# Sums of weighted rows moved one slot back in a software-pipelined graph-attention kernel

## The edit

- `sums` of a group runs one slot later on TensorE (group s - 1 in slot s), and now ahead of `terms` instead of behind it. `add` runs one slot later on VectorE (group s - 2 in slot s). The wait of `sums` on `added` and the two banks stay as they are.
- The rests and third pieces have rings of four buffers instead of two, and their waits on `g_mm` are looser by two.
- `fetch` is issued one slot later.
- `terms` loads the tile numbers of its own two groups, in place of all eight at the head of the body.
- To make room, `ones` and the layer's small weights move into the arena, and `head_max` writes its unused elementwise output over the mask that it has read.

```diff
 def terms(m, n, u):                                   # TensorE
-    (tiles were loaded by load_tiles(head_tile, m), eight, at the head of one())
+    tiles = nc.values_load_multi_w_load_instructions(
+        head_tile[:, bass.ds(m * CH + 2 * n, 2)], engines=[mybir.EngineType.PE], ...)[1]
...
                     for s in range(CH):               # TensorE, one()
...
+                        lag, n = (3, s - 1) if s else (4, CH - 1)
+                        if at.valid(lag):
+                            sums(m - lag, n, at.turn(lag), at.ring(lag))
                         if p and s % 2 == 0 and at.valid(0):
-                            terms(m, s // 2, u, tiles)
-                        if at.valid(3):
-                            sums(m - 3, s, at.turn(3), at.ring(3))
+                            terms(m, s // 2, u)
                         if s == 4 and at.valid(2):
...
                             to_edges(*at.chunk(2))
...
-                        lag, n = (3, s - 1) if s else (4, CH - 1)       # VectorE, add
+                        lag, n = (3, s - 2) if s > 1 else (4, CH - 2 + s)
...
-                    at_least(dve, g_mm, GB + grp - 1 if not first(m, 1) or n > 1 else 0)   # rests
+                    at_least(dve, g_mm, GB + grp - 3 if not first(m, 1) or n > 3 else 0)
...
-                    at_least(pool, g_mm, GB + CH * m + n - 1 if not first(m, 1) or n > 1 else 0)   # third
+                    at_least(pool, g_mm, GB + CH * m + n - 3 if not first(m, 1) or n > 3 else 0)
...
-                        if s and at.valid(0):                            # GpSimd, fetch
-                            fetch(m + 1, s - 1, (u + 1) % RING)
-                        elif s == 0 and not first(m, 1) and not last(m, CHUNKS + 1):
-                            fetch(m, CH - 1, u)
+                        if s > 1 and at.valid(0):
+                            fetch(m + 1, s - 2, (u + 1) % RING)
+                        elif s < 2 and not first(m, 1) and not last(m, CHUNKS + 1):
+                            fetch(m, CH - 2 + s, u)
```

More of the change, by code:

```diff
@@ L118, in build @@
         group_no = sb("group_no", [P, BLOCKS])
-        ones = sb("ones", [P, P])
         pick = sb("pick", [3 * CH, CH * P], BF16)
@@ L124, in build @@
         small_max = sb("small_max", [P, NT])[:]
[L125 to L129, removed]
         ab = sb("ab", [D + 1, 2 * RELS])
@@ L180, in build @@
         A_REST = A_HOT + 4 * R * P
-        A_THIRD = A_REST + 2 * R * W0
-        A_JUNK = A_THIRD + 2 * R * W0 // 2
-        A_SEL = A_JUNK + R * P // 2
+        A_THIRD = A_REST + 4 * R * W0
+        A_JUNK = A_THIRD + 4 * R * W0 // 2
+        A_SEL = A_JUNK
         A_TOH = A_SEL + CCOLS * RELS
@@ L251, in build @@
         edge_oh = ring(A_HOT, 4, R * P, BF16)
-        row_rest = ring(A_REST, 2, R * W0)
-        row_third = ring(A_THIRD, 2, R * W0 // 2, BF16)
+        row_rest = ring(A_REST, 4, R * W0)
+        row_third = ring(A_THIRD, 4, R * W0 // 2, BF16)
         def upper(view):
             return view.bitcast(BF16).rearrange("p (n two) -> p n two", two=2)[:, :, 1]
-        junk_max = part(A_JUNK, R * P // 2, BF16)
         head_sel = part(A_SEL, CCOLS * RELS)
@@ L264, in build @@
         p_r = [part(A_PF + (2 + n) * TAB * 2 * RELS, TAB * 2 * RELS) for n in range(2)]
-        A_KEEP = A_IDX - 2 * P - P - GROUP * P // 2 - 3 * NT // 2
+        A_WTS = A_TMP + NT * D
+        fcw_sb = part(A_WTS, 2 * D)[0:D, :]
+        fcwb = part(A_WTS + 2 * D, D + 1)[0:D, :]
+        fcwa = part(A_WTS + 3 * D + 1, D + 1)[0:D, :]
+        rel_sb = part(A_WTS + 4 * D + 2, D)[0:RELS, :]
+        relT = part(A_WTS + 5 * D + 2, RELS)[0:D, :]
+        assert A_WTS + 5 * D + 2 + RELS <= A_OI
+        A_KEEP = A_IDX - 2 * P - P - GROUP * P // 2 - 3 * NT // 2 - P
         earlier2 = part(A_KEEP, 2 * P)
@@ L272, in build @@
         zeros_bf = part(A_KEEP + 3 * P + GROUP * P // 2, 3 * NT // 2, BF16)
+        ones = part(A_KEEP + 3 * P + GROUP * P // 2 + 3 * NT // 2, P)
         at, stop = 0, A_KEEP
@@ L492, in _ @@
             sp.dma_start(params[:, 1:2], eps_d[:].unsqueeze(0).to_broadcast([P, 1])).then_inc(loaded, 16)
-            sp.dma_start(fcw_sb[:], fcw_d).then_inc(loaded, 16)
+            sp.dma_start(fcw_sb, fcw_d).then_inc(loaded, 16)
             sp.dma_start(fcwb[:, D:D + 1], fcb_d[:].unsqueeze(1)).then_inc(loaded, 16)
-            sp.dma_start(rel_sb[:], rel_d).then_inc(loaded, 16)
+            sp.dma_start(rel_sb, rel_d).then_inc(loaded, 16)
             def load_x(n_ready):
@@ L656, in _ @@
                                  pattern=[[1, P]], channel_multiplier=-1))
-            link(g.memset(ones[:], 1.0))
+            link(g.memset(ones, 1.0))
             link(g.memset(zeros_bf, 0.0))
@@ L700, in third @@
                 def third(m, n):
-                    at_least(pool, g_mm, GB + CH * m + n - 1 if not first(m, 1) or n > 1 else 0)
+                    at_least(pool, g_mm, GB + CH * m + n - 3 if not first(m, 1) or n > 3 else 0)
                     pool.wait_ge(rest_ready, GB + CH * m + n + 1)
-                    g.tensor_tensor(row_third[n % 2], row_rest[n % 2], upper(row_rest[n % 2]),
+                    g.tensor_tensor(row_third[n % 4], row_rest[n % 4], upper(row_rest[n % 4]),
                                     ALU.subtract).then_inc(third_ready, 1)
@@ L1000, in _ @@
             ask()
-            link(v.tensor_copy(relT[:], banks[7][0:D, 0:RELS]))
+            link(v.tensor_copy(relT, banks[7][0:D, 0:RELS]))
             ask()
@@ L1387, in head_max @@
                     dve.sem_inc(dve_begun, 1)
-                    v.tensor_tensor_reduce(out=junk_max, in0=banks[2 + n % 2][:, 0:R * P], in1=mask[n % 4], scale=1.0,
+                    v.tensor_tensor_reduce(out=mask[n % 4], in0=banks[2 + n % 2][:, 0:R * P], in1=mask[n % 4], scale=1.0,
                                            scalar=2 * NEG, op0=ALU.add, op1=ALU.max,
@@ L1444, in rests @@
                     dve.wait_ge(weighed, GB + grp + 1)
-                    at_least(dve, g_mm, GB + grp - 1 if not first(m, 1) or n > 1 else 0)
+                    at_least(dve, g_mm, GB + grp - 3 if not first(m, 1) or n > 3 else 0)
                     rows = gin[u * CH + n][:, 0:R * W0]
-                    v.tensor_tensor(row_rest[n % 2], rows, upper(rows), ALU.subtract).then_inc(rest_ready, 1)
+                    v.tensor_tensor(row_rest[n % 4], rows, upper(rows), ALU.subtract).then_inc(rest_ready, 1)
                 def tile_of(m, n):
@@ L1516, in head_phase @@
                 ring_loop(dve, one, 3)
-                add(CHUNKS - 1, CH - 1, (CHUNKS - 1) % RING, tile_of(CHUNKS - 1, CH - 1))
+                for n in (CH - 2, CH - 1):
+                    add(CHUNKS - 1, n, (CHUNKS - 1) % RING, tile_of(CHUNKS - 1, n))
                 dve.wait_ge(added, GB + QG)
@@ L1637, in run @@
                 ins.then_inc(from_pe, 1)
-            run([("T", banks[7][0:D, 0:RELS], rel_sb[:], identity[0:RELS, 0:RELS])])
-            run([("M", banks[7][0:D + 1, 0:RELS], fcwb[:], relT[:]),
-                 ("M", banks[7][0:D + 1, RELS:2 * RELS], fcwa[:], relT[:])])
+            run([("T", banks[7][0:D, 0:RELS], rel_sb, identity[0:RELS, 0:RELS])])
+            run([("M", banks[7][0:D + 1, 0:RELS], fcwb, relT),
+                 ("M", banks[7][0:D + 1, RELS:2 * RELS], fcwa, relT)])
             count = banks[6][:, 0:NT]
@@ L1657, in _ @@
                      skip_group_check=True).then_inc(hist_mm, 1)
-            run([("M", banks[7][:, 0:NT], ones[:], q_f),
+            run([("M", banks[7][:, 0:NT], ones, q_f),
                  ("M", banks[7][:, P:P + NT], lower_of, q_f)])
@@ L1782, in head_phase, with terms @@
                 GB, CB, RB = QG * p, CHUNKS * p, CHUNKS // RING * p
-                def terms(m, n, u, tiles):
+                def terms(m, n, u):
+                    tiles = nc.values_load_multi_w_load_instructions(
+                        head_tile[:, bass.ds(m * CH + 2 * n, 2)], engines=[mybir.EngineType.PE], min_val=0, max_val=NT - 1,
+                        skip_runtime_bounds_check_because="at most the last tile when made")[1]
                     zb = QG // 2 * (p - 1)
@@ L1791, in terms @@
                                                head_oh[u][:, (gr * R + r) * P:(gr * R + r + 1) * P],
-                                               php[:, bass.ds(tiles[gr] * (3 * RELS) + k * RELS, RELS)],
+                                               php[:, bass.ds(tiles[gr % 2] * (3 * RELS) + k * RELS, RELS)],
                                                start=k == 0, stop=k == 2)
@@ L1844, in sums @@
                         row = slice(r * W0, (r + 1) * W0)
-                        cuts = (upper(gin[u * CH + n][:, row]), upper(row_rest[n % 2][:, row]), row_third[n % 2][:, row])
+                        cuts = (upper(gin[u * CH + n][:, row]), upper(row_rest[n % 4][:, row]), row_third[n % 4][:, row])
                         for k, cut in enumerate(cuts):
@@ L1853, in one @@
                     at = Places(m, i, u)
```

(3 more changed lines are left out.)

## What the kernel has to compute

```python
# layer 0
amax = segment_max(alpha, row_f); ex = exp(alpha - amax[row_f])
a = ex / (segment_sum(ex, row_f)[row_f] + EPS_SOFTMAX)
out = segment_sum(a[:, None] * xn[col_f], row_f)
# layer 1, two hops
a_input = concatenate([emb[head], emb[tail]], axis=-1)
h = a_input @ fc_w.T + fc_b
e = sum(h * rel_e, axis=-1); e = where(e > 0, e, LEAKY_SLOPE * e)
m = segment_max(e, head); ex = exp(e - m[head])
w = ex / segment_sum(ex, head)[head]
agg_emb = segment_sum(emb[tail] * w[:, None], head) + emb
```

## Baseline

| what | value |
|---|---|
| time, median of 3 (lowest to highest) | 17,693.07 us (17,686.61 to 17,699.57) |
| time of the profiled execution | 17,672.13 us |
| its span | 17,670.2 us |
| busy: TensorE, weight loads, VectorE, ScalarE, GpSimd | 66%, 52%, 71%, 51%, 52% |
| 7000 to 9000 us (head phase of pass 0): TensorE, VectorE busy | 1147.55, 1624.23 us |
| 11300 to 13300 us (head phase of pass 1): TensorE, VectorE busy | 1432.75, 1530.32 us |
| granted TensorE clock in these two stretches | 0.50, 0.51 of full speed |

### One profiled run, no edit

How to read it: one execution, slowest core, us unless ns; L and a number is a source line. 1 busy time by engine, 2 the same in 40 slices (tenths; PEclk the granted TensorE clock), 3 DMA queues, 4 the chain that set the end, 5 groups by cost and what they waited for, 6 DMA issues and landing times.

```text
span 17670.2 us, 484246 instructions
## 1 busy us (share of the span) xinstructions
PE 11587.6 (66%) x137166; PEld 9227.4 (52%) x137167; DVE 12564.8 (71%) x42970; ACT 9079.8 (51%) x30201; POOL 9152.5 (52%) x9997
## 2 busy tenths in 40 slices
PE   4976777777774534555554666777776666777775
PEld 3666666666664532333333665555554665555554
DVE  6777777777771116888887677777777667777777
ACT  0077777777772324555553333555554333555554
POOL 0077777777777775555552002555554002555554
PEclk9977777777776665555555887555555887555555
DMA  1000000000008974555553665444443666444444
GB/s 58 0 3 2 2 2 2 2 2 2 2 3 307 349 256 157 188 186 184 185 187 101 223 229 197 143 143 144 143 144 109 207 229 202 144 144 143 144 142 128
DMA packets 1087008, 2269.86 MB, mean 128 GB/s; under 512 B 281027, under 2 KB 683843, under 8 KB 961092
## 3 DMA queue, kind: packets, MB, share of 16 engines
q1 hardware_dynamic: 811716, 1842.86, 30.8%
q0 software_dynamic: 273536, 407.45, 9.3%
HBM read 1445.60 MB, written 804.09 MB: 127 GB/s over the span
## 4 chain that ended last, share of the span: by engine, by line
issue 23%; POOL 19%; PE 8%; DMA 5%; DVE 4%; SPq 1%; DVEq 1%; POOLq 0%; ACT 0%; ACTq 0%
POOL arena L714 12%; POOL arena L704 7%; PE bank L1771 5%; DMA arena<-tail_one_hots 5%; PE bank L1847 1%; DVE arena L1264 1%; PE bank L1813 1%; PE bank L1803 1%; DVE arena L1447 1%; PE bank L1887 0%; DVEq L1450 0%; DVE arena L1259 0%; SPq L565 0%; ACT arena L807 0%; DVE arena L1388 0%
## 5 line engine op out<-in xcount | busy, mean ns | idle before, releaser
L714 POOL DMA_INDIRECT arena<-tail_rows,idx_c x2904 | 2875.1, 990 | 3357.2 <-DVE idx_c L1291 2708.6
L678 POOL DMA_INDIRECT sorted_records<-arena x3232 | 3454.3, 1069 | 1861.3 <-DVE arena L1149 994.6
L1847 PE MATMUL bank<-arena 128*128 128x65 bf16 x34560 | 2384.1, 242 | 2079.4 <-POOL arena L704 1953.0
L1847 PEld LDWEIGHTS bank<-arena 128*128 128x128 bf16 x34560 | 1973.8, 129 | 3040.9 <-issue 1650.3
L704 POOL TENSOR_TENSOR arena<-arena 128x260 bf16<-128x260 f32 x2880 | 1811.5, 629 | 2855.4 <-DVE arena L1447 2815.1
L851 ACT ACTIVATE arena<-arena,expo 128x65 f32<-128x65 f32 x11520 | 3036.6, 334 | 11.7
L1771 PE MATMUL bank<-arena 128*128 x34560 | 2130.1, 233 | 1230.0 <-DMA arena<-tail_one_hots 504.0
L768 ACT ACTIVATE arena<-arena 128x98 bf16<-128x98 bf16 x9696 | 2775.5, 374 | 0.0
L1388 DVE CUSTOM_DVE_ANT_0 arena<-bank,arena 128x512 bf16<-128x512 f32 x2880 | 1983.6, 689 | 1109.7 <-PE bank L1813 766.6
L1771 PEld LDWEIGHTS bank<-arena 128*128 128x128 bf16 x34560 | 2026.0, 114 | 1334.5 <-issue 1302.9
L807 ACT COPY arena<-bank 128x256 f32<-128x256 f32 x2880 | 1077.8, 374 | 2280.8 <-PE bank L1771 2266.2
(11 more groups left out here) (271 smaller groups left out, 18520.0 us busy)
## 6 DMA issues: line engine op xcount, KB each, us to landing
tail_rows<-arena SPq DMA_DIRECT2D x360, 1056.0 KB
arena<-tail_one_hots SPq DMA_DIRECT2D x240, 1024.0 KB, 7.2
arena<-head_one_hots SPq DMA_DIRECT2D x240, 1024.0 KB, 6.5
arena<-edge_one_hots SPq DMA_DIRECT2D x960, 256.0 KB, 3.0
arena<-tail_lo_rows SPq DMA_DIRECT2D x120, 1024.0 KB
tail_one_hots<-arena SPq DMA_DIRECT2D x120, 1024.0 KB
arena<-head_lo_rows SPq DMA_DIRECT2D x120, 1024.0 KB
head_one_hots<-arena SPq DMA_DIRECT2D x120, 1024.0 KB, 9.4
```

The lines of the kernel that those rows point to most:

```text
L678: g.indirect_dma_start(out=rec_d, out_offset=bass.IndirectOffsetOnAxis(ap=dest8[k][:, s:s + 1], axis=0), in_=rec8[k][:, 4 * s:4 * s + 4], ...
L714: g.indirect_dma_start(out=gin[u * CH + n], out_offset=None, in_=rows_d, in_offset=bass.IndirectOffsetOnAxis(ap=idx_c[u % 2][:, n:n + 1], ...
L1847: ins = t.matmul(banks[5 + n % 2][:, 0:W0], edge_oh[n // 2][:, (n % 2 * R + r) * P:(n % 2 * R + r + 1) * P], cut, start=r == 0 and k == 0, ...
```

## A guess before measuring

In the head phases VectorE and TensorE were taken to hold each other in step. Passes 1 and 2 +790 us, pass 0 -90 us, sorting and tail unchanged: +700 us, so 18,390 us, range 17,900 to 18,750.

## Timing with the edit

Run time went up by 2.5%.

The changed kernel took 18,127.78 us (median of 4 runs, 18,119.71 to 18,134.96), the kernel before 17,693.85 us in the same comparison: ratio 1.0248, 95% interval 1.0233 to 1.0263. It is slower by 434 us.

A forecast was written before the change was run, and what follows sets the result against it.

The forecast's parts named there:

- the forecast mechanism: TensorE, passes 1 and 2: with two banks the sums wait for the previous slot's addition, and the head terms come behind.
- forecast: 90: Pass 0, which has no terms: half of its wait for the spread may go, -90 us over 120 chunks.
- The row of jobs after the wait: TensorE, even slots, from an addition's end to the next maximum: 3.6 us, in slot 4 also 1.02 us of edge products.
- the gap ahead of the terms: TensorE, even slots: 0.4 us of loading two tile numbers and 0.44 us of issue before the terms.
- the gain of the later sums: Sums' wait in the head phases: only about 0.3 us won in the row looked at, perhaps 0.6 us elsewhere.
- the +790 us of the forecast: Passes 1 and 2: waits lengthen the 21.4 us chunk by 3 to 4 us; 240 chunks at 3.3 us.
- 196 us in 2000 us: Head phases: VectorE's maximum waits for TensorE's spread, 196 us of a 2000 us stretch.
- The eight-number load returns nothing: Head phases: the eight-number load that goes lay beside VectorE's reduction, so removing it gains nothing.
- The rival: Loads prepared under sums, terms in VectorE's shadow: 0.7 us a chunk won, 17,440 us; faster by over 0.2% given 0.16.

## Afterwards

### Why the prediction was right

**The main cause.** The changed kernel is slower because TensorE now carries out the head terms behind the sums' wait for VectorE's addition, in every even slot of passes 1 and 2, in place of ahead of it. That wait lasts 2.01 us in slot 4 of the chunk looked at. Before, the terms ran ahead of it and filled such waits; now they are added after it, and the spread for which VectorE's next maximum waits comes behind them. Three runs show it. The changed kernel with the terms alone put ahead of the sums again took 17,251.4 us in place of 18,127.8. The kernel before with nothing changed but the sums ahead of the terms took 18,103.0 us in place of 17,690.8 (ratio 1.0238); there the wait ahead of the sums is for the third piece. And the changed kernel with a third bank, so that the sums of even slots no longer wait for the addition just before, took 17,021.2 us with order and loads left as changed. So the order cost as much as it did because that wait stood ahead of the terms: with two banks, the sums of slot s wait for the addition of slot s - 1, whether sums and additions run a slot later or not. Whether the order would still cost something with three banks is not shown.

**The parts, by ratio to the kernel before.**

| terms and sums | sums and additions | tile numbers | ratio |
|---|---|---|---|
| terms first | as before | eight | 1 |
| terms first | as before | two | 1.0013 |
| terms first | a slot later | eight | 0.9806 |
| terms first | a slot later | two | 0.9755 |
| sums first | as before | eight | 1.0238 |
| sums first | a slot later | eight | 1.0039 |
| sums first | a slot later | two (the change) | 1.0248 |

"A slot later" stands for sums, additions and gathers, with rings of four. The parts do not simply add up: the order costs 2.4% with eight numbers loaded at the head of the body, with sums a slot later or not, and 5.1% with two loaded by the terms. That the order alone (1.0238) comes so near the whole change (1.0248) is chance: beside it the later sums win 1.9% and the small loads then lose 2.1%.

**The direction was right, and by the forecast mechanism.** The prediction, 18,390 us with a range of 17,900 to 18,750, said that the banks stay two, so the sums still wait for the addition of the slot before; that the terms come behind this wait; that the loss is in passes 1 and 2 and pass 0 gains a little. The head phases of passes 1 and 2 grew by 510 us together, that of pass 0 fell by 72 us (forecast: 90; half of the 142 us in 88 chunks that it went by is 97 over 120). Of the two phases together, putting the sums ahead of the terms costs 451 us beside later sums and eight loads (5053.4 to 5504.8 us), and the small loads 342 us more (5504.8 to 5846.6 us).

**The row of jobs after the wait was somewhat too long.** In slot 4 the prediction put it at 3.6 us (its terms add up to 3.54) plus 1.02 us of edge products, from the addition to the maximum of the next slot; the trace has 4.11 us (12315.91 to 12320.02). Too large in it was the gap ahead of the terms, 0.84 us of load and issue where the trace has 0.19 us, with terms that take 1.34 us in place of 1.19 because their weights come late.

**The term that was mis-sized** is the gain of the later sums. The prediction named 0.3 us in slot 4 and perhaps 0.6 us elsewhere in a chunk, and its sum has no term for them in passes 1 and 2. With the later sums alone (terms first, eight numbers) a chunk of pass 1 took 21.28 in place of 22.43 us, 1.15 us less, and the two passes 283 us less. On top of that, the new order and the small loads cost 793 us (5053.4 to 5846.6 us), which is nearly the +790 us of the forecast. 793 less 283 is the 510 us measured in these passes: hence 434 us in all where 700 were forecast. That the 790 us came out so close is partly luck, as the row in slot 4 was put 0.5 us too long.

The gain is what the prediction said of it, a shorter wait for pieces, only larger (the later gathers and the longer rings came with it and were not taken apart). TensorE's wait ahead of the sums fell from 3.69 to 2.76 us a chunk, and VectorE's wait for the spread from 3.30 to 2.61 us. The prediction read the latter too small: it took 196 us in 2000 us, and left out 97.4 us in 99 waits that the profile puts down to ScalarE's mask. All of these end 0.22 to 0.33 us after the end of a spread, while the mask that the maximum needed was, in the one followed through the timeline, done 3.5 us before the maximum started. So they are waits for the spread too.

**"The eight-number load returns nothing"** was nearly right where the terms come first: small loads in place of it give 0.5% beside the later sums (0.9755 against 0.9806) and nothing without them (1.0013). But small loads are not free everywhere. Behind the sums they hold up the terms' first weight load, which otherwise starts 0.25 us before the sums end, and there the changed kernel with eight numbers at the head of the body took 17,763.5 us, 364 us less.

**The rival** (registers prepared under the sums, terms in the shadow of VectorE, 17,440 us) would have needed the wait for the addition to be out of the way. It did not happen with two banks: even with the registers loaded ahead the sums waited 2.01 us in slot 4. With three banks it did, and the time was 17,021 us.

### What to carry to other kernels

In a list of jobs that an engine carries out in order, as TensorE does here, put work that waits for nothing ahead of the job that waits for the other engine, never between it and the result that the other engine needs next. Before making a stage later to loosen a pipeline, count the buffers at both its ends: here the producer's ring went from two to four and the lag grew by a slot, but the output had two banks, and the wait on them kept its distance of one slot until a third bank was found. Small register loads belong behind an instruction long enough to cover them, as the 0.60 us spread did here. And before a wait in the profile is put down to the engine it names, look whether that engine's result was the one needed: the last thing to end is not always the releaser.

### What had not been expected of the hardware

- TensorE's weight loads ran ahead of running matmuls only where the addresses were ready: 0.25 us ahead of the end of the sums with the numbers in registers, 0.19 us behind it with two of them loaded at that place. Over passes 1 and 2 the two numbers loaded at that place cost 342 us, where at most 260 had been expected.
- A group of small loads cost nothing behind a 0.60 us matmul: ahead of the terms the weight loader's gap was 0.44 us both with eight numbers loaded at the head of the body (the kernel before) and with two loaded there (the run with the order put back).
